# Shift rows of the first attention made chunk by chunk inside the token projections, with its first operands loaded there

### What does this kernel compute?

```python
x = x + L0_xattn(layernorm(x), ctx)     # self-attention (causal) plus attention to the context
x = x + L0_ffn(layernorm(x))
x = x + L1_xattn(layernorm(x), ctx)     # attention to the context
x = x + L1_ffn(x)                       # product quantised to int8
# L0_xattn: B, T, TC, C, H, D = 2, 1024, 2048, 512, 16, 32
q, k, v = heads(x @ Wq + bq), heads(x @ Wk + bk), heads(x @ Wv + bv)
y = softmax(causal(q @ k.T / sqrt(D))) @ v
qc, kc, vc = heads(x @ Wcq + bcq), heads(ctx @ Wck + bck), heads(ctx @ Wcv + bcv)
y = y + softmax(qc @ kc.T / sqrt(D)) @ vc
out = y @ Wp + bp
```

### What does the change do?

`shift_rows` is no longer called for the first attention. `project_tokens` takes its steps chunk by chunk: norms between the value groups, the bound with the largest key norm of the batch so far, its root, the rows and their stores. After the second chunk SyncE loads the operands and shifts of the first three units there; units of batch 0 now come first. `exact_shifts` loads the shifts of these units again if its flag is set.

```diff
-            q2, kmax = s.sb("q2", [P, 2, B * T], F32), s.sb("kmax", [P, NX], F32)
-            project_tokens(nc, io, scr, const, q2, kmax)
             segments = [Segment(s, f"ctx{k}", TC, ctx0, False, False) for k in range(2)] + [Segment(s, "own", T, own, True, True)]
-            shift_rows(nc, "sh0", const, [(q2[:, 0, :], kmax[:], QC, scr["M"][0]),
-                                          (q2[:, 1, :], const["kmax_ctx"][:, 0, :], TC // CH, scr["M"][1])], 0, scr, segments)
...
+            order = [g * B + b for b in range(B) for g in range(HG)]
+            first_units = [(segments[0], order[0]), (segments[2], order[0]), (segments[1], order[1])]
+            project_tokens(nc, io, scr, const, first_units)
+            exact_shifts(nc, "exa0", const, scr, T, own, True, 0, [first_units[1]])
+            exact_shifts(nc, "exa1", const, scr, TC, ctx0, False, 1, [first_units[0], first_units[2]])
+            attention(nc, "att0", const, scr, [(seg, n) for k, n in enumerate(order) for seg in (segments[k % 2], segments[2])], True, 2, 8)
# project_tokens: SyncE
+                def store_rows(i):
+                    sp.wait_ge(rows_done, i + 1)
+                    for n in range(2):
+                        for g in range(HG):
+                            sp.dma_start(scr["M"][n][g, i // QC, :, i % QC * CH:(i % QC + 1) * CH], rows[g * D:g * D + HPG, n, :]).then_inc(rows_stored, 16)
+
+                def load_unit(seg, n):
+                    sp.wait_ge(stored, START + NST * QC)
+                    sp.wait_ge(rows_stored, 16 * 2 * HG * QC)
+                    seg.load_operands(sp, scr, n)
+                    seg.load_shifts(sp, n)
...
+                sp.wait_ge(key_row_set, 1)
+                for seg, _ in first_units:
+                    sp.dma_start(seg.k[SROW:SK].rearrange("r c h n -> r (c h) n"),
+                                 key_row[:].to_broadcast([1, HPG * seg.kt * P // CH, CH])).then_inc(seg.row_set, 16)
                 for i in range(0, NX - 1):
-                    wait_alone(sp, s.sp_passed, s.xn_ready, START + (i + 1) * TT)
+                    sp.wait_ge(s.xn_ready, START + (i + 1) * TT)
                     load(i + 1)
                     stores(i)
+                    store_rows(i)
+                    if i == QC - 1:
+                        for seg, n in first_units:
+                            load_unit(seg, n)
                 stores(NX - 1)
+                store_rows(NX - 1)
                 sp.wait_ge(stored, START + NST * NX)
+                sp.wait_ge(rows_stored, 16 * 2 * HG * NX)
...
# project_tokens: TensorE
+                def norms(i, k):
+
+                    z = NORM_ORDER[k]
+                    pe.wait_ge(sq_done, START + i * 3 * CT + CT * (z + 1))
+                    if 3 * i + k >= 2:
+                        pe.wait_ge(norm_read, 3 * i + k - 1)
+                    for j in range(CT):
+                        mm = pe.matmul(norm[j * D:(j + 1) * D, (3 * i + k) % 2, :], const["headsum"][:], sq[:, z, j, :], start=True, stop=True)
+                    mm.then_inc(norm_done, 1)
...
+                        if (kind, j) == ("v", 0):
+                            norms(i, 0)
+                        if (kind, j) == ("v", 1):
+                            norms(i, 1)
+                            norms(i, 2)
# project_tokens: ScalarE, at the end of each chunk
+                def root_of_bounds(i):
+                    act.wait_ge(norm_read, 3 * i + 3)
+                    if i:
+                        act.wait_ge(rows_done, i)
+                    act.activation(root_b, prod, ACT.Sqrt).then_inc(root_done, 1)
# project_tokens: VectorE
+                        if (kind, z, j) == ("k", 0, 0) and not first:
+                            shifts(i - 1)
                         if (kind, z, j) == ("k", NORM_AT, 0) and not last:
                             normalise(i + 1)
...
+                            if j == 0:
+                                own_keys(i)
+                            elif j == 1:
+                                bounds(i, 0)
+                                bounds(i, 1)
+                            elif j == 3:
+                                dve.wait_ge(norm_read, 3 * i + 3)
+                                dve.tensor_reduce(top[:, :, i:i + 1], prod, AX.X, ALU.max).then_inc(own_max_done, 1)
...
+                def own_keys(i):
+
+                    dve.wait_ge(norm_done, START + 3 * i + 1)
+                    dve.tensor_reduce(kmax[:, i:i + 1], norm[:, 3 * i % 2, :], AX.X, ALU.max).then_inc(norm_read, 1)
+                    dve.wait_ge(norm_read, 3 * i + 1)
+                    dve.tensor_reduce(kmax_so_far[:, i // QC:i // QC + 1], kmax[:, i // QC * QC:i + 1], AX.X, ALU.max).then_inc(own_max_done, 1)
+
+                def bounds(i, n):
+
+                    of_keys = kmax_ctx if n else kmax_so_far
+                    dve.wait_ge(norm_done, START + 3 * i + n + 2)
...
+                    dve.tensor_scalar(prod[:, n, :], norm[:, (3 * i + n + 1) % 2, :], of_keys[:, i // QC:i // QC + 1], None, ALU.mult).then_inc(norm_read, 1)
+
+                def shifts(i):
+
+                    dve.wait_ge(root_done, i + 1)
+                    if i:
+                        dve.wait_ge(rows_stored, 16 * 2 * HG * i)
+                    dve.tensor_scalar(rows[:], root_b, -1.0 / SHIFT, -SHIFT_MAX, ALU.mult, ALU.max).then_inc(rows_done, 1)
...
+                dve.wait_ge(own_max_done, 2 * NX)
+                dve.tensor_reduce(top_all[:], top[:], AX.X, ALU.max).then_inc(top_done, 1)
...
+                shifts(NX - 1)
# attention: no first loads if they were made before
-                for k, seg in enumerate(segments):
+                for k, seg in enumerate(segments if not loaded else ()):
```

More of the change, by code:

```diff
@@ L428, in _, with exact_shifts @@
                     sp.wait_ge(seg.row_set, 16)
-def exact_shifts(nc, name, const, scr, keys, source, causal, which):
+def exact_shifts(nc, name, const, scr, keys, source, causal, which, first_units=()):
     with Stage(nc, name) as s:
@@ L444, in exact_shifts @@
             "mm_done read cleared edge_out edge_cut most_done turned_done rows_done rows_stored")
+        reloaded = s.sem("reloaded")
         tiles_ = [(h, qt, kc) for h in range(HPG) for qt in range(QT) for kc in range(KC) if not causal or kc <= qt * P // CH]
@@ L466, in body @@
                     sp.wait_ge(rows_stored, START + 16 * TURNS)
+                    for k, (used, n) in enumerate(first_units):
+                        sp.dma_start(used.q[SROW:SK], used.shifts_of(n)).then_inc(reloaded, 16)
+                    sp.wait_ge(reloaded, 16 * len(first_units))
                 when_flagged(sp, body)
@@ L520, in _, with project_tokens @@
                 when_flagged(dve, body)
-def project_tokens(nc, io, scr, const, q2, kmax):
+def project_tokens(nc, io, scr, const, first_units):
     with Stage(nc, "tok") as s:
@@ L543, in project_tokens @@
         sq = s.sb("sq", [P, 3, CT, CH], BF16)
+        prod, root_b = w32[:, 0, 0:2, :], w32[:, 1, 0:2, :]
+        rows = s.sb("rows", [P, 2, CH], F16)
+        kmax, kmax_so_far = s.sb("kmax", [P, NX], F32), s.sb("kmax_so_far", [P, B], F32)
+        kmax_ctx = s.sb("kmax_ctx", [P, B], F32)
+        top, top_all, over = s.sb("top", [P, 2, NX], F32), s.sb("top_all", [P, 2], F32), s.sb("over", [P, 2], F32)
+        key_row = s.sb("key_row", [1, 1, CH], F16)
         layer_norm_buffers(s)
@@ L550, in project_tokens @@
         sq_done, norm_done, norm_read, stored = s.sems("sq_done norm_done norm_read stored")
+        ctx_max_done, own_max_done, root_done, rows_done, rows_stored = s.sems("ctx_max_done own_max_done root_done rows_done rows_stored")
+        top_done, votes_done, flags_done, key_row_set = s.sems("top_done votes_done flags_done key_row_set")
+        NORM_ORDER = (1, 0, 2)
         r = Ring([("t", 0, j) for j in range(CT)] + [("k", z, j) for z in range(3) for j in range(CT)]
@@ L583, in _ @@
                     sp.dma_start(w32[:, z % 2], rearranged_weight(io[names[z]])).then_inc(w_loaded[z % 2], 16)
+                sp.wait_ge(key_row_set, 1)
+                for seg, _ in first_units:
+                    sp.dma_start(seg.k[SROW:SK].rearrange("r c h n -> r (c h) n"),
+                                 key_row[:].to_broadcast([1, HPG * seg.kt * P // CH, CH])).then_inc(seg.row_set, 16)
                 for i in range(0, NX - 1):
-                    wait_alone(sp, s.sp_passed, s.xn_ready, START + (i + 1) * TT)
+                    sp.wait_ge(s.xn_ready, START + (i + 1) * TT)
                     load(i + 1)
                     stores(i)
+                    store_rows(i)
+                    if i == QC - 1:
+                        for seg, n in first_units:
+                            load_unit(seg, n)
                 stores(NX - 1)
+                store_rows(NX - 1)
                 sp.wait_ge(stored, START + NST * NX)
+                sp.wait_ge(rows_stored, 16 * 2 * HG * NX)
+                for seg, _ in first_units:
```

(47 more changed lines are left out.)

### Where does the old version spend its time?

How to read it: one execution, slowest core, us unless ns; L and a number is a source line. 1 busy time by engine, 2 the same in 40 slices (tenths; PEclk the granted TensorE clock), 3 DMA queues, 4 the chain that set the end, 5 groups by cost and what they waited for, 6 DMA issues and landing times. The chain is left out here.

```text
span 2302.9 us, 51395 instructions
## 1 busy us (share of the span) xinstructions
PE 2076.9 (90%) x22252; PEld 892.5 (39%) x22252; DVE 1609.9 (70%) x1928; ACT 1415.6 (61%) x1691; POOL 225.4 (10%) x238
## 2 busy tenths in 40 slices
PE   6996999399999999999769898999669999999986
PEld 3443444134443444443334444444324334434332
DVE  4555544399999999999745333331359999999967
ACT  3222322199999999999632212121169999999935
POOL 2332222000000000000012120201000000000003
PEclk9998999699999999999979999999879999999998
DMA  5556432434044044031043101000152222243031
GB/s 164 201 193 205 146 110 92 123 76 96 14 107 107 12 98 107 27 83 48 30 137 109 55 19 55 19 19 19 56 122 62 69 58 49 48 123 70 11 119 73
DMA packets 158078, 191.89 MB, mean 83 GB/s; under 512 B 17577, under 2 KB 120241, under 8 KB 156818
## 3 DMA queue, kind: packets, MB, share of 16 engines
q1 hardware_dynamic: 157842, 188.50, 29.0%
HBM read 116.89 MB, written 71.50 MB: 82 GB/s over the span
## 5 line engine op out<-in xcount | busy, mean ns | idle before, releaser
L1015 ACT ACTIVATE att_pt<-att_sc 128x1024 f32<-128x1024 f32 (+1 forms) x1216 | 1097.8, 1043 | 30.5 <-PE att_sc L922 20.4
L1042 DVE TENSOR_TENSOR att_acc<-att_acc,att_pt 128x1024 f32<-128x1024 f32 (+3 forms) x816 | 893.7, 1155 | 16.2 <-ACT att_pt L1015 16.2
L918 PE MATMUL att_sc<-keys_ctx_q,keys_ctx_k 97*32 97x512 f16 x8192 | 548.3, 382 | 53.4 <-DMA keys_ctx_q<-M 47.7
L936 PE MATMUL att_po<-att_pt,keys_ctx_v 128*32 128x512 f32 x4096 | 529.1, 592 | 0.0
L918 PEld LDWEIGHTS att_sc<-keys_ctx_q,keys_ctx_k 97*32 97x32 f16 x8192 | 211.6, 96 | 499.6 <-issue 268.2
L936 PEld LDWEIGHTS att_po<-att_pt,keys_ctx_v 128*32 128x32 f32 x4096 | 123.5, 110 | 100.5 <-issue 0.6
L1042 DVE TENSOR_TENSOR att_acc<-att_pt 128x1024 f32<-128x1024 f32 (+1 forms) x96 | 108.9, 1175 | 74.5 <-ACT att_pt L1015 74.5
L947 PE MATMUL att_pden<-att_pt,const_ones 128*32 128x256 f32 x1600 | 125.1, 388 | 0.0
L1503 DVE TENSOR_TENSOR ffn_htl<-ffn_h,ffn_hth 128x512 f16<-128x512 f32 x64 | 48.5, 765 | 100.6 <-POOL ffn_hth L1434 100.6
L1508 DVE SCALAR_TENSOR_TENSOR ffn_tmp<-ffn_main,ffn_b 128x512 f32<-128x512 f32 x16 | 11.1, 691 | 130.1 <-PE ffn_main L163 130.1
L1370 ACT ACTIVATE ffn_h<-ffn_main,ffn_b 128x512 f32<-128x512 f32 x64 | 43.7, 687 | 91.9 <-PE ffn_main L163 84.1
(11 more groups left out here) (238 smaller groups left out, 2663.1 us busy)
## 6 DMA issues: line engine op xcount, KB each, us to landing
VC<-ctx_v SPq DMA_DIRECT2D x16, 1024.0 KB, 4.2
keys_ctx_v<-VC SPq DMA_DIRECT2D x16, 1024.0 KB, 8.1
keys_ctx_k<-KH SPq DMA_DIRECT2D x32, 384.0 KB, 9.6
KH<-ctx_kh SPq DMA_DIRECT2D x16, 512.0 KB, 3.0
KL<-ctx_kl SPq DMA_DIRECT2D x16, 512.0 KB, 4.1
keys_ctx_q<-QH SPq DMA_DIRECT2D x64, 128.0 KB, 9.7
ffn_w<-in_L_ffn_W_dram SPq DMA_DIRECT2D x8, 1024.0 KB, 5.8
keys_ctx_k<-KL SPq DMA_DIRECT2D x16, 384.0 KB, 9.3
```

The source lines that it names most:

```text
L918: mm = pe.matmul(sc[keys, 2 * (u % SLOTS) + h, cut:CH], seg.k[:, kt // TT, head, kt % TT * P + band * D:kt % TT * P + (band + 1) * D], seg ...
L936: mm = pe.matmul(po[part, cut:CH], seg.v[:, kt, part], exps(i)[:, h, cut:CH], start=first, stop=last, skip_group_check=True)
L1015: act.activation(exps(i)[:, 2 * pair:2 * pair + 2, cut:CH], sc[:, 2 * (u % SLOTS):2 * (u % SLOTS) + 2, cut:CH], ACT.Exp, scale=EXP_SCALE). ...
L1042: dve.tensor_tensor(a[:, heads, cut:CH], other[:, heads, cut:CH], p[:, heads, cut:CH], ALU.add).then_inc(add_done, 1)
```

### What were the times without the change?

| | |
|---|---|
| Time, median of 3 runs | 2303.7 us (2300.29 to 2304.27) |
| Profiled execution: its time / its span | 2304.66 us / 2302.9 us |
| PE (matmul) busy | 2076.9 us, 90% |
| DVE (VectorE) busy | 1609.9 us, 70% |
| ACT (ScalarE) busy | 1415.6 us, 61% |
| DMA | 191.89 MB, mean 83 GB/s |

### What happened to the run time?

The edit hardly moved the run time (+0.41%).

The changed kernel takes 2311.8 us (median of 6 runs, 2309.82 to 2316.69) against 2303.11 us before: ratio 1.0041, 95% interval 1.0029 to 1.0054. The profiled execution took 2311.23 us with a span of 2309.4 us.

A forecast was written before the change was run, and what follows sets the result against it. TensorE was taken to set the pace until the last value group, then wait 38 us for shifts; the change shortens that but makes x wait behind operands: 2303.7 - 20 + 30 = about 2313 us, range 2293 to 2328.

The forecast's parts named there:

- a gain of 20 us: Between last value group and first score: scores start some 18 us after the projections instead of 38, about 20 us gained.
- a wait worth 30 us: Chunk 3's x queued behind three units: TensorE stall likeliest about 28 us, plus 2 us for a fallen clock.
- 3 us of maximum and scaling: After the last value group: one chunk's maximum and scaling remain on the path, about 3 us.
- 5 us of issuing eight row stores: After the last value group: issuing eight row stores remains, 5 us as before.
- 3 us for them to land: After the last row stores are issued: their landing, an estimated 3 us; it was 7.7 us before the change.
- 6.8 us of stage ends and flag tests: Before the first score: stage ends and two flag tests stay the same 6.8 us.
- 42 to 60 us after the first of them is issued: Load of x for chunk 3, 1 MB behind about 8.7 MB on one queue: lands at 54 to 71 us into chunk 2.
- The wait of TensorE: Chunk 2: TensorE stops near 39 us, resumes at 62 to 79 us, 23 to 40 us late, likeliest about 28 us.
- 2 us for the clock: After TensorE's wait: 2 us for a clock that fell while it waited, granted 0.58 in the old gap.
- three terms that were off: In chunk 2: operands first issued at 11.5 us, TensorE stops near 39 us, normalisation before it resumes some 7 us.
- the ring of six PSUM banks: Chunk 2: TensorE, at 2.6 us per group of twelve matmuls, can fill six banks, then stops near 39 us.
- The way to the other side: Load of x not waiting behind operands: stall shrinks to a few microseconds, about 2287 us; chance of faster 0.24.

### Why was the prediction right?

The main cause: the load of x for the fourth chunk of tokens (chunk 3) stands in SyncE's program behind the loads of three units of attention operands, 8.7 MB. VectorE asked for x at 350.85 us; it was issued at 365.54 us and landed at 380.22 us. VectorE stood 29.4 us and TensorE 26.3 us. With this one load put ahead of the operands and nothing else changed, the kernel took 2283.95 us, 0.8% under the kernel before, in place of 2311.8 us. So the change is a gain of 19.6 us (2303.53 - 2283.95) and a wait that costs 27.9 us; their difference is 8.3 us, and 8.7 us were measured.

The prediction named both, a gain of 20 us and a wait worth 30 us, and their mechanisms are those of the runs. Inside both sums, terms were off and cancelled, so that the totals came so close is partly luck.

- **The gain was put at about 20 us; it is 19.6 us.** Between the last value group and the first score the forecast left 18 us of 38: 3 us of maximum and scaling, 5 us of issuing eight row stores, 3 us for them to land (an estimate with no row under it) and 6.8 us of stage ends and flag tests. Measured were 2.9, 3.0, 0.9 and 6.9 us, 13.7 us in all. So the gap shrank by 24.3 us and not 20. With x issued first, the projections gave back 2.4 us of it: their last value group came at 420.19 us in place of 417.75 us, a cost that the forecast did not have. That leaves 21.9 us at the first score; the last 2.3 us down to 19.6 us are not explained.
- **The gain needs the loads.** With the rows made chunk by chunk but the operands loaded when the attention starts, the kernel took 2303.11 us, as before, since TensorE then waited 32.0 us ahead of its first score. The new order of the units alone, put into the kernel before, also left the time at 2303.11 us.
- **x behind the operands was to land 42 to 60 us after the first of them is issued; it took 47.6 us** (332.66 to 380.22 us). The bounds were 9.7 MB at 229 and at 160 GB/s. The DMA engines moved 225 to 246 GB/s in this stretch, near the first, but some 11.0 million bytes and not only the 10.0 million of the units and x: the stores of chunk 2, issued behind x, moved with it.
- **The wait of TensorE was put at 28 us, likeliest, and 2 us for the clock; it was 26.3 us, and some 2 us at the lower clock.** The granted clock was 0.50 at the end of the wait; the first matmuls took 0.61 us instead of 0.38 us, and the next value group was read 5.1 us after the norms where 3.2 us had been usual. Under the 26.3 us lie three terms that were off. Counted from the first transposes of chunk 2, at 323.95 us, the operands were first issued after 8.7 us and not 11.5; TensorE stopped after 41.7 us and not 39; and it resumed 11.7 us after x had landed, not some 7. With 47.6 us to the landing the forecast's own terms give 11.5 + 47.6 + 7 - 39 = 27.1 us.
- **The reason for TensorE's stop was only half of it.** The forecast let the ring of six PSUM banks stop TensorE near the end of the second value group. It did stop there, at 365.65 us, where by the program's count no bank was free; but the changed kernel puts the norms between the value groups, and they wait for VectorE to read the keys' norm. VectorE freed a first bank at 388.7 us (387.91 + 0.74) and had read that norm only at 391.8 us. By these rows the norms made the wait some 3 us longer, an estimate that no run tested alone.
- **The way to the other side, x served early, about 2287 us,** was not what happened in the changed kernel, but it is close to what the kernel takes when x is issued first: 2283.95 us.
- **What the forecast did not foresee:** with x behind two of the three units the kernel took 2298.96 us and TensorE waited 15.7 us, not the 6 us that the bytes ahead of x would give. x landed 17.9 us after its own issue, and by the bytes moved in that time loads issued behind it shared the DMA engines with it. With all three units behind it and none ahead it landed after 5.6 us.

### What carries over to other kernels?

Before bulk loads are hoisted into an earlier stage, look for the small load of that stage which the same engine issues behind them, and compare its landing with the moment at which it is asked for; here one load of 1 MB moved ahead of 8.7 MB turned 0.4% slower into 0.8% faster. Price such a queue from a stretch in which like loads were moved, scaled by how busy the DMA engines were (229 GB/s from the old gap, 225 to 246 measured), not by the mean over the span (83 GB/s). A step taken off the path is only worth what the next wait behind it leaves: rows made early gave nothing until the operands were early too.

### What did the runs show of the hardware beyond that?

- A load's time to landing depended on what was in flight when it was issued: x took 14.7 us with three units ahead of it and stores behind, 17.9 us with two units ahead and the third behind, but 5.6 us with all three behind, as good as the 5.9 us that is the median of the changed kernel's four loads.
- SyncE's issues themselves grew long while megabytes were in flight: in the changed kernel a store that is issued in 0.37 to 0.39 us elsewhere took 3.86 us behind x, and the 42 issues from the first operand to x took 32.9 us, where at the 0.47 us of the first few they would have taken some 20 us (an estimate). That is most of the 14.7 us by which x was issued after VectorE had asked for it; what held SyncE up is not shown.
- The rate of a loaded queue is not one figure. With x first, the engines moved 236 GB/s while the units were loaded, and 389 GB/s a little later, when the stores of chunk 2 and the rows were under way:

```profile
332.90:366.00 33.10, 33.10 (x162) 14.61 (x160) 16.44 (x30) 7.54 (x12) 12.17 (x12) 1.00 1.11 236
380.00:386.00 6.00, 6.00 (x29) 2.74 (x28) 0.00 (x0) 0.00 (x0) 0.00 (x0) 1.00 1.07 389
```

- The clock can fall at the opening of a chunk, but does not each time. There TensorE makes 16 transposes and stands 2.03 us. In chunk 3 without loads during the projections, the granted clock is 1.00 from 371 to 375 us and 0.66 from 375 to 380 us, a stretch at both levels, and the first matmuls take up to 0.63 us:

```profile
371.00:375.00 4.00, 2.23 (x18) 1.68 (x16) 3.70 (x6) 2.17 (x4) 0.00 (x0) 1.00 0.50 191
375.00:380.00 5.00, 4.39 (x13) 1.70 (x14) 1.11 (x2) 0.00 (x0) 0.00 (x0) 0.66 0.17 64
375.61 0.54 PE L161 MATMUL tok_ring<-tok_xh,tok_wh 128*128 128x512 f16 x1 [2.03 <-DVE tok_xl L771]
```

  In chunk 2 of the same run, and in chunk 3 of the changed kernel, TensorE stands the same 2.03 us and the clock stays at 1.00. With x issued first, chunk 3 opens at the lower clock too: nine matmuls take 3.6 us instead of 1.9. These 1.7 us are most of the 2.4 us by which its last value group came late. All this is read from single profiled executions.
